# TensorE's inner iterations: an engine loop against straight code

**Profiler page.** How to read it: one execution, slowest core, us unless ns; L and a number is a source line. 1 busy time by engine, 2 the same in 40 slices (tenths; PEclk the granted TensorE clock), 3 DMA queues, 4 the chain that set the end, 5 groups by cost and what they waited for, 6 DMA issues and landing times.

```text
span 2218.9 us, 57710 instructions
## 1 busy us (share of the span) xinstructions
PE 1891.3 (85%) x21376; PEld 1446.2 (65%) x21376; DVE 1740.4 (78%) x3113; ACT 1650.5 (74%) x3063; POOL 1075.3 (48%) x653
## 2 busy tenths in 40 slices
PE   5889876989798898789887988987898988889983
PEld 3455434767676776677666777766776776777762
DVE  6688649988788888778887888887787788888853
ACT  4667646888787787778877887877787778778860
POOL 3533215654554545645555554555454555455530
PEclk7899978999899999999999999999999998999996
DMA  2000001111211111111112111021111121110110
GB/s 73 2 3 1 26 25 41 35 45 29 62 33 47 48 31 61 33 48 41 38 37 63 33 47 48 25 67 32 45 44 37 37 59 38 40 55 21 42 35 24
DMA packets 59091, 86.04 MB, mean 39 GB/s; under 512 B 30456, under 2 KB 37944, under 8 KB 58808
## 3 DMA queue, kind: packets, MB, share of 16 engines
q1 hardware_dynamic: 58808, 81.89, 12.6%
HBM read 20.08 MB, written 2.10 MB: 10 GB/s over the span
## 4 chain that ended last, share of the span: by engine, by line
PE 46%; issue 15%; DVE 11%; ACT 6%; SPq 2%; DMA 1%; DVEq 0%; ACTq 0%; POOL 0%; POOLq 0%
PE ffn_ps L1630 7%; PE score_ps L1616 6%; PE turn_ps L1599 5%; PE proj_ps L1559 5%; PE turn_ps L1574 5%; PE proj_ps L1560 4%; PE proj_ps L1561 4%; PE ffn_ps L1657 3%; PE turn_ps L1583 3%; PE ffn_ps L1663 3%; DVE ready L889 2%; DVE turned L874 2%; SPq L388 1%; DVE probs L899 1%; PE score_ps L1610 1%
## 5 line engine op out<-in xcount | busy, mean ns | idle before, releaser
L563 POOL TENSOR_TENSOR unit<-unit,table 128x1024 f32<-128x1024 f32 x192 | 507.2, 2662 | 474.1 <-ACT squares L1173 345.4
L568 POOL TENSOR_TENSOR probs<-probs,rrow 128x512 f32<-128x512 f32 x192 | 365.2, 1902 | 225.9 <-DVE rrow L910 225.8
L1574 PE MATMUL turn_ps<-ident,ready 128*128 128x128 f32 x1536 | 235.4, 279 | 155.4 <-ACT q_diag L1207 73.3
L1574 PEld LDWEIGHTS turn_ps<-ident,ready 128*128 128x128 f32 x1536 | 183.8, 143 | 223.3 <-issue 157.7
L1559 PE MATMUL proj_ps<-wqkv_hi,shift_lo 128*128 128x512 f32 x576 | 312.4, 542 | 17.8 <-ACT unit L1166 11.9
L889 DVE TENSOR_TENSOR ready<-turned,rnorm 128x1024 f32<-128x1024 f32 x192 | 243.8, 1280 | 90.8 <-PE turn_ps L1574 86.3
L1166 ACT ACTIVATE unit<-proj_ps 128x512 f32<-128x512 f32 x384 | 230.3, 600 | 26.1 <-PE proj_ps L1561 15.6
L1222 ACT ACTIVATE probsT<-turn_ps 64x512 f32<-64x512 f32 x384 | 227.3, 592 | 17.4 <-PE turn_ps L1583 13.2
L1560 PE MATMUL proj_ps<-wqkv_lo,shift_hi 128*128 128x512 f32 x576 | 236.1, 410 | 0.0
L880 DVE TENSOR_TENSOR turned<-turned,unit 128x1024 f32<-128x1024 f32 x192 | 233.4, 1216 | 2.1 <-POOL unit L563 2.1
L1561 PE MATMUL proj_ps<-wqkv_hi,shift_hi 128*128 128x512 f32 x576 | 234.3, 407 | 0.0
(11 more groups left out here) (149 smaller groups left out, 4059.4 us busy)
## 6 DMA issues: line engine op xcount, KB each, us to landing
v_odd<-v_even SPq DMA_DIRECT2D x96, 384.0 KB, 3.5
v_odd<-v_even SPq DMA_DIRECT2D x72, 128.0 KB, 3.4
xcur<-XB SPq DMA_DIRECT2D x23, 256.0 KB, 3.6
gelu<-in_wqkv SPq DMA_DIRECT2D x14, 256.0 KB, 3.4
wo_s<-in_wo SPq DMA_DIRECT2D x6, 512.0 KB, 3.4
gelu<-in_wqkv SPq DMA_DIRECT2D x6, 512.0 KB, 3.7
f_shift<-xmid SPq DMA_DIRECT2D x24, 128.0 KB
f_shift<-xmid SPq DMA_DIRECT2D x24, 127.0 KB
```

The lines of the kernel that those rows point to most:

```text
L563: pool.tensor_tensor(qk_rows(s, j), qk_rows(s, j), heads(row, H), ALU.mult).then_inc(own_out, 1)
L568: pool.tensor_tensor(probs[:, j], probs[:, j], each(rrow[:, j], 2 * WIN), ALU.mult).then_inc(probs_out, 1)
L1574: ins = pe.transpose(turn_ps[:, j, m * P:(m + 1) * P], ready[:, c, pair, :].rearrange("p h d -> p (h d)"), ident[:])
```

**Timings so far.**

| | us |
|---|---|
| device time, median of 3 (lowest, highest) | 2213.83 (2212.83, 2215.93) |
| the profiled execution's own time | 2220.71 |
| its span in the trace | 2218.9 |
| PE busy | 1891.3 (85%) |
| DVE busy | 1740.4 (78%) |
| ACT busy | 1650.5 (74%) |
| POOL busy | 1075.3 (48%) |

**Reference program.**

```python
def reference(x, ...):
    x = x + layernorm(attn(layernorm(x)))        # 16 heads of 8, causal
    x = x + layernorm(ffn_stack(layernorm(x)))
    return x

def ffn_stack(x, ...):
    for i in range(6):                           # DEPTH
        x = attn_layer(shift_tokens(x), Wqkv[i], q_scale[i], k_scale[i], Wo[i]) + x
        x = ffn_layer(shift_tokens(x), ln_g[i], ln_b[i], W1[i], b1[i], W2[i], b2[i]) + x
    return x
# attn_layer: q, k, v = split(x @ Wqkv) for 16 heads of 64; l2norm of q and k, scales and rotary;
#   softmax in windows of 32 queries by 64 keys; times v; @ Wo
# ffn_layer: layer norm, @ W1 (128 -> 2 * 341), a * gelu(gate), @ W2
```

**Change tried.** The engine loop around TensorE's `sequence(it)` becomes a Python loop: the body is emitted 22 times, one behind the other, with `it` and `g` as constants. No operation, order or wait of it changes; the loops of the other engines stay.

```diff
             sequence(0, first=True)
-            with pe.Fori(1, LAST) as it:
+            for it in range(1, LAST):
                 sequence(it)
             sequence(LAST, last=True)
```

**After the run.** New time over old: 0.9703, so faster.

The kernel with the straight code takes 2148.80 us (median of 4, 2140.70 to 2156.11) against 2214.57 us (median of 4, 2212.83 to 2215.93): the ratio is 0.9703, with a 95% interval of 0.966 to 0.9745, or 65.8 us less. The profiled execution took 2153.89 us, with a span of 2152.1 us, 66.8 us shorter than the span of before.

What follows compares the result with a forecast made beforehand. A chain handing work between PE, DVE and ACT was taken to bound the inner iterations. 38 us for 21 branches plus 2 us for register instructions gave 2213.8 - 40 = 2174 us, 8 times in 10 between 2152 and 2200.

Steps and rivals of the forecast that it cites:

- The sign: Whole kernel: faster by over 0.2% with chance 0.89, within 0.2% 0.07, slower 0.04.
- the pause itself: Between two bodies of TensorE's inner loop: PE stands idle for 2.33 us, and for 2.48 us at another boundary.
- the price of a pause: At each boundary of TensorE's inner loop: 1.8 us gained, 38 us for 21 branches taken.
- The branch back, with the body's first instructions being fetched again, is the pause of PE: End of TensorE's loop body: the 2.33 us of PE idle time read as the branch and a new fetch.
- PE gains up to 2.3 us a boundary, but DVE and ACT, next in the chain, only 1.7 to 1.9, so 1.8 us each and 38 us for 21: At inner boundaries: the waits of DVE and ACT limit the gain to 1.8 us each, 38 us in all.
- The register instructions ahead of the waits hide, 2 us for them: Ahead of TensorE's waits: register instructions hide behind queued matmuls, so removing them was counted as 2 us.
- The later waits start from PE's own work and shift with it, so little is lost: Within an iteration: waits for shifted rows and next layer's weights move with PE, so little of the 38 us is lost.
- Straight code should fetch no more than the loop: TensorE's instruction fetches: the loop already streams 3.65 MB, about 64 bper instruction in bytes, and straight code needs no more.
- straight code run short: Strongest opposite case, inner iterations: instructions run short, 1 us more each than the branch cost, ending at 2236 us.
- The loops of DVE and ACT make pauses of their own, which PE's pause partly hides: Milder miss, at loop boundaries of DVE and ACT: half of the gain stays, about 2193 us.

**Why the prediction was wrong.**

The prediction said 2174 us (2152 to 2200), and 2148.80 us was measured, 65.8 us less than before where 40 was forecast. The sign and the pause itself were right; one term of the sum, the price of a pause, was too small, and another, the clock behind it, was missing.

What makes the outcome: TensorE's branch back to the start of its loop took 3.56 to 4.13 us each of the 21 times it was taken, over a body of 1678 records; in each of them an instruction packet starts 0.9 to 1.5 us after the branch, and the branch ends 1.3 to 1.6 us after that packet has landed. With two iterations in a trip (11 branches fewer) the kernel took 2175.34 us, with eleven in a trip (one branch left) 2146.96 us, and with 15 of the 16 score products of each half tile left out, so that the body had 1198 records, the branches lasted 0.21 to 0.23 us, no packet came between them, and the loop was as fast as straight code of the same work (2114.13 against 2115.74 us). That the body's start was no longer held and was fetched again is the reading that fits these times and packets; the contents of a packet are not in the traces.

The steps, one by one:

- "The branch back, with the body's first instructions being fetched again, is the pause of PE": right for the branch, as just shown; for the fetch it is the reading that fits. The trace of before had the record itself, on the loop's line, with its median of 3.87 us; its own line is where to look for the cost of a loop.
- "PE gains up to 2.3 us a boundary, but DVE and ACT, next in the chain, only 1.7 to 1.9, so 1.8 us each and 38 us for 21": this step failed. The boundary was worth 2.57 us, by the ten iterations with a full clock on both sides, and PE's whole lead of 2.5 us was still there at the end of the iteration. Two things were off. The pause is longer than the idle time shown ahead of the group: at the boundary read for the prediction the transposes took 2.93 us from start to start, where a group of four without pause takes 0.44 us, so 2.5 us, which is also the mean of all 21. And the single wait of DVE (1.68 us) isn't what DVE loses: over the whole trace DVE's waits for these transposes at `ready` fell from 86.3 to 38.1 us, 2.3 us for each of 21 branches. In size: 54 us in place of 38.
- The clock was not in the sum, and that term was missing. Behind 11 of the 21 pauses matmuls of 0.40 us took up to 0.63 us; in three such stretches of 3.4 us the granted clock was 0.52 to 0.58 in the mean (the traces have the clock at 1.0 or 0.5 and at nothing between, 0.50 from 951.00 to 952.00 us in the kernel before), and from the transposes behind the pause to the first score products it took 4.11 to 4.24 us in place of 2.63. These iterations gained 4.15 us and not 2.57, together 17 us. After the change the clock was 1.00 behind all 21 boundaries. The pause and the clock can be told apart: with two iterations in a trip the clock stayed at 1.00 behind seven of the ten pauses left, which cost 2.08 us each against straight code, and fell behind three, which cost 3.75 us; none of that kernel's eleven boundaries without a pause had a low clock. Why it falls behind one such pause and not behind the next is not shown.
- "The register instructions ahead of the waits hide, 2 us for them": they hide altogether. With two trips of eleven iterations and 1106 of them left the kernel took 2146.96 us, with straight code and 310 it took 2148.80 us; in the iterations without a branch the two traces differ by 0.2 us in all.
- "The later waits start from PE's own work and shift with it, so little is lost": right. PE's wait for DVE's xcur was 2.29 us before and 2.33 us after in the iteration that was compared group by group.
- "Straight code should fetch no more than the loop": right, and the loop fetched more, 3.65 against 2.75 MB, 9 packets a trip where its 1678 records would need 6.6 at the straight code's rate. Nor did straight code run short: no pause stands where the branches were.
- "The loops of DVE and ACT make pauses of their own, which PE's pause partly hides", named as a milder way to miss: it did not come. The record of DVE's branch lasts 0.056 us at the median, and the gain was whole.

The two terms together, 54.0 - 37.8 = 16.2 and 17.4 us, make 33.6 us. Against them stand the 2 us for register work, which weren't there to win, and in the profiled run 4.7 us that were lost ahead of the first inner boundary, in code that the change doesn't touch. That leaves 26.9 us, which is the miss in the profiled run to rounding (66.8 us of span where 40 was forecast); by the medians the miss is 25.8 us.

**What to carry to other kernels.**

Look up the branch record on each engine loop's own line before anything else: here records of 3.3 to 4.1 us, with an instruction packet inside, stood at every branch back over a body of 1678 records or more. At the boundary of the earlier trace rows the record of 3.89 us, less the 1.84 us for which the matmuls ahead still ran, leaves 2.05 of the 2.33 us of idle time. The 21 pauses cost 54 us, and the low clock behind eleven of them 17 us more. It wasn't necessary to write this loop out in full: two trips of eleven iterations gave the same time to within the spread (2146.96 against 2148.80 us), and a loop over a body of 1198 records was as fast as straight code of the same work (2114.13 against 2115.74 us). Register arithmetic for the targets of waits was not what this loop cost: 1106 register instructions against 310 made no difference that was measured.

**What the runs showed of the hardware.**

The taken branches of TensorE in these runs lasted 0.24 us over the 1351 records of the first attention's loop (the kernel before) and 0.21 to 0.23 us over the 1198 records of the short body, with not one instruction packet on q8 between the branches; they lasted 3.56 to 4.13 us over 1678 records (the kernel before), 3.31 to 3.55 us over 3343 (two iterations in a trip) and 3.79 us over 18328 (eleven in a trip). No body between 1351 and 1678 records was run. The last branch of each of these loops, which isn't taken, lasts 0.083 us.

DVE's loop over the same iterations has branch records of 56 ns at the median, in the trace of before:

```profile
L1026 DVEq COMPARE_BRANCH  x22: 50/56/78, 494.0 to 2102.5; - x22
```

The same change to that loop would therefore be expected to gain little at the branch itself; it was not run.

A pause of TensorE of about 2.5 us cost 2.57 us or 4.15 us, by whether the clock fell behind it; in the kernel before, it fell behind 11 of 21 nearly equal pauses (idle time of 1.98 to 2.56 us), and the length didn't decide it: it fell behind one of 1.99 us and not behind one of 2.56 us.
